# Loads issued one a half, 2 KB rows for x and the output, casts of chunks 2 to 7 on GpSimd, another order of units in the last stage

**Trace summary.** One profiled execution on the slowest core, in us unless ns is written; L12 is line 12 of the kernel. 1 busy time (PEld: TensorE's weight loads), 2 busy tenths in 40 slices (PEclk: granted clock), 3 DMA queues, 4 the chain that ended last, 5 costly groups with the idle time before them and its releaser, 6 DMA issues.

```text
span 195.4 us, 8257 instructions
## 1 busy us (share of the span) xinstructions
PE 163.3 (84%) x3482; PEld 112.8 (58%) x3483; DVE 165.2 (85%) x426; ACT 129.6 (66%) x194; POOL 93.7 (48%) x151
## 2 busy tenths in 40 slices
PE   7678959999999999999899999998986385348990
PEld 2235635876777677587577676786764121014880
DVE  4999870798899899999987989999887999986892
ACT  8459844466947758658568646756366599947970
POOL 3281990556875876676686464525051810005100
PEclk9999995899999999999999999999996579965597
DMA  5933881010110110101101101000000000000266
GB/s 175 304 99 96 243 303 54 3 57 31 33 57 7 56 43 17 57 18 42 57 17 44 59 3 57 32 34 3 3 3 2 0 0 0 3 0 0 84 174 175
DMA packets 12885, 11.95 MB, mean 61 GB/s; under 512 B 1392, under 2 KB 9584, under 8 KB 12848
## 3 DMA queue, kind: packets, MB, share of 16 engines
q1 hardware_dynamic: 12848, 11.42, 18.2%
HBM read 5.51 MB, written 2.10 MB: 39 GB/s over the span
## 4 chain that ended last, share of the span: by engine, by line
PE 46%; DVE 32%; issue 9%; ACT 8%; DMA 2%; ACTq 1%; POOL 1%; DVEq 0%
DVE hmax L1057 9%; PE banks L373 8%; PE banks L340 8%; PE banks L327 7%; PE banks L288 6%; DVE nmx L839 6%; ACT xn L681 4%; PE banks L391 3%; PE banks L307 3%; PE banks L385 3%; PE banks L359 2%; DVE stats L796 2%; DMA res<-in_x 2%; PE banks L296 1%; DVE res L1095 1%
## 5 line engine op out<-in xcount | busy, mean ns | idle before, releaser
L839 DVE TENSOR_REDUCE nmx<-banks 128x16 f32<-128x1024 f32 x32 | 37.7, 1219 | 6.9 <-PE banks L327 6.9
L632 ACT ACTIVATE hidden<-banks 128x1024 f32<-128x1024 f32 x32 | 31.0, 1021 | 11.6 <-PE banks L359 11.6
L373 PEld LDWEIGHTS banks<-v_blk,hidden 128*64 128x64 f32 x960 | 29.2, 138 | 5.8 <-issue 5.8
L373 PE MATMUL banks<-v_blk,hidden 128*64 128x18 f32 x960 | 30.7, 212 | 0.0
L340 PE MATMUL banks<-hidden,rows_k 32*64 32x128 f32 x1024 | 23.5, 285 | 5.3 <-issue 2.3
L340 PEld LDWEIGHTS banks<-hidden,rows_k 32*64 32x64 f32 x1024 | 15.6, 133 | 9.5 <-issue 7.6
L327 PE MATMUL banks<-hidden,rows_q 32*64 32x256 f32 x512 | 18.0, 386 | 1.6 <-DVE rows_q L822 1.2
L664 ACT ACTIVATE hidden<-banks,b1s,s 128x1024 f32<-128x1024 f32 (+1 forms) x17 | 18.1, 1183 | 1.9 <-remote 1.2
L628 ACT ACTIVATE mT<-banks 128x128 bf16<-128x128 f32 x16 | 4.4, 277 | 22.4 <-PE banks L351 22.4
L1057 DVE TENSOR_REDUCE hmax<-hidden 128x1 f32<-128x1024 f32 (+1 forms) x17 | 18.5, 1147 | 0.4 <-ACT hidden L664 0.4
L721 POOL TENSOR_TENSOR by_sink<-turnedk,early_sb 128x512 f32<-128x512 f32 x8 | 10.2, 1273 | 14.9 <-ACT turnedk L566 14.9
(11 more groups left out here) (141 smaller groups left out, 357.7 us busy)
## 6 DMA issues: line engine op xcount, KB each, us to landing
res<-in_x SPq DMA_DIRECT2D x8, 256.0 KB, 6.4
hidden<-in_ctxT SPq DMA_DIRECT2D x8, 256.0 KB, 6.6
hidden<-rows_q SPq DMA_DIRECT2D x30, 64.0 KB, 2.3
hidden<-rows_k SPq DMA_DIRECT2D x28, 64.0 KB, 2.4
out<-res SPq DMA_DIRECT2D x6, 256.0 KB, 2.6
late_sb<-in_late SPq DMA_DIRECT2D x1, 578.0 KB, 8.6
out<-res SPq DMA_DIRECT2D x4, 128.0 KB, 2.2
mid_sb<-in_mid SPq DMA_DIRECT2D x1, 384.5 KB, 6.5
```

What stands on the lines that cost most here:

```text
L373: mm = nc.tensor.matmul(bank[6][e * SEQ:(e + 1) * SEQ, (t * PAIRS + j) * VC:(t * PAIRS + j + 1) * VC], probs[i % 2][:, j // 2, j % 2, t, e ...
L632: nc.scalar.activation(probs[i % 2][:, g:g + 2, :, :, :, :].rearrange("p g s t e q -> p (g s t e q)"), scores[:, g:g + 2, :].rearrange("p ...
L839: nc.vector.tensor_reduce(nmx[i % 2][:, g:g + 2, :].rearrange("p g x -> p (g x)"), scores[:, g:g + 2, :].rearrange("p g (x k) -> p (g x) k ...
```

**Timings so far.**

| what | value |
|---|---|
| time, median of 3 runs | 196.92 us (196.53 to 196.93) |
| the profiled execution | 197.2 us, span 195.4 us |
| PE, DVE, ACT, POOL busy | 163.3, 165.2, 129.6, 93.7 us |
| 13 to 140 us (attention) | PE busy 118.02 of 127.00 us, granted clock 0.97 |
| 157 to 172 us (gelu and maxima) | DVE busy 14.61, ACT 15.00 of 15.00 us, POOL 0.04 |
| 177 to 187 us (last stage) | DVE busy 7.86, ACT 10.00 of 10.00 us |
| largest rates in the page's 40 slices | 243 and 303 GB/s, from 19.5 to 29.3 us |
| first x chunk on the chain | 2.94 us, from 0.72 us |
| 13 maxima in one run on DVE (L1057) | 160.33 to 175.06 us |
| last `finish` ends, span ends | 191.62, 195.4 us |

**Computes.**

```python
def quant(x):                        # per tensor, 127 steps
    scale = max(max(abs(x)), 1e-6) / 127
    return round(x / scale), scale

def qlinear(x, w, b):
    xq, sx = quant(x); wq, sw = quant(w)
    return (xq @ wq.T + b) * (sw * sx)

# x, ctx: 64 sequences x 64 tokens x 128, f32; 16 heads of 8
q, k, v = proj(layernorm(x), Wq, bq), proj(ctx, Wk, bk), proj(ctx, Wv, bv)
q, k = rope(q), rope(k)
x = x + softmax(q @ k.T / sqrt(8)) @ v @ Wo.T + bo
h = gelu(qlinear(layernorm(x), w1, b1))      # w1: 512 x 128, exact gelu
x = x + qlinear(h, w2, b2)                   # w2: 128 x 512
```

**Modification.**

- SyncE issues only x of chunk 2 ahead of the first `place`, then the context of chunk 2 and x of chunk 3. From then on each half issues one load behind its `place`, the late weights in half 9.
- Rows of x and of the output in DRAM are permuted so that the four token rows of one partition lie together, 2 KB.
- x: chunk 0 is scaled and cast on VectorE, chunk 1 scaled on ScalarE and cast on VectorE, chunks 2 to 7 are scaled and cast on GpSimd.
- Last stage: VectorE scales unit 1 too (ScalarE did), GpSimd scales and casts unit 4 (VectorE cast it), and VectorE's order of casts and `finish` calls is another.

```diff
-    BY_DVE = 2
-    H_SCALER = ("dve",) + 3 * ("act",) + ("pool",) + 5 * ("act",)
+    H_SCALER = ("dve", "dve", "act", "act", "pool") + 5 * ("act",)
...
-        x_tiles = x.rearrange("(t p) d -> p t d", p=P)
-        out_tiles = out.rearrange("(t p) d -> p t d", p=P)
+        x_tiles = x.rearrange("(c p t) d -> p c t d", p=P, t=TPC)
+        out_tiles = out.rearrange("(c p t) d -> p c t d", p=P, t=TPC)
...
+        def rounded(u):
+            return sum(H_SCALER[v] != "pool" for v in range(u + 1))
...
-            for c in range(2, 4):
-                load_x(c)
-                load_c(c)
+            load_x(2)
...
             place(Q, 0, (2, 3))
-            for c in range(4, NCH):
-                load_x(c)
-                load_c(c)
-            sp.dma_start(late_sb[:, :], late).then_inc(late_loaded, 16)
+            load_c(2)
+            load_x(3)
             for i in range(NH):
                 n, c = roped_in(i)
                 if c < NCH:
                     place(n, c)
+                later = (i + 7) // 2 if i % 2 else (i + 6) // 2
+                if later < NCH:
+                    if i % 2:
+                        load_x(later)
+                    else:
+                        load_c(later)
+                elif i == 9:
+                    sp.dma_start(late_sb[:, :], late).then_inc(late_loaded, 16)
...
# TensorE
-                pe.wait_ge(q_dve, first + count)
+                pe.wait_ge(q_dve, min(first + count, 2))
+                wait(pe, q_pool, first + count - 2)
...
-                pe.wait_ge(hq_ready, u + 1)
+                if H_SCALER[u] == "pool":
+                    pe.wait_ge(hq_pool, MC)
+                else:
+                    pe.wait_ge(hq_ready, rounded(u))
...
# ScalarE
             nc.scalar.activation(s1[:, :], sx[:, :], ACT.Copy, scale=wscale[:, 0:1]).then_inc(x_scaled, 1)
+            act.wait_ge(scale_step, NH + 2)
+            nc.scalar.activation(x_int[:, 1, :], flat_tiles(xn2, 1), ACT.Copy, scale=inv_x[:, 0:1]).then_inc(z_act, 1)
...
# GpSimd
-            def scale_x(c):
+            def quantize_x(c):
                 pool.wait_ge(xnT_copied, c + 1)
                 nc.gpsimd.tensor_scalar(x_int[:, c, :], flat_tiles(xn2, c), inv_x[:, 0:1], 0.0, ALU.mult,
                                         ALU.add).then_inc(z_pool, 1)
+                pool.wait_ge(z_pool, c - 1)
+                nc.gpsimd.tensor_scalar(xqT[:, c, :], x_int[:, c, :], 1.0, 0.0, ALU.mult, ALU.add).then_inc(q_pool, 1)
             pool.wait_ge(scale_step, NH + 2)
-            for c in range(BY_DVE, NCH):
-                scale_x(c)
-
-            def scale_h(u):
+            pool.wait_ge(q_dve, 1)
+            for c in range(2, NCH):
+                quantize_x(c)
+
+            def quantize_h(u):
                 c = UNITS[u][0]
-                pool.wait_ge(hq_ready, u - 3)
                 for m in range(MC):
-                    nc.gpsimd.tensor_scalar(h_int[:, u % 4, m, unit_tokens(u)], hidden[:, m, c, unit_tokens(u)], inv_h[:, 0:1],
-                                            0.0, ALU.mult, ALU.add).then_inc(zh_pool, 1)
+                    nc.gpsimd.tensor_scalar(x_int[:, m, :], hidden[:, m, c, :], inv_h[:, 0:1], 0.0, ALU.mult,
+                                            ALU.add).then_inc(zh_pool, 1)
+                pool.wait_ge(o_psum, u - 3)
+                for m in range(MC):
+                    pool.wait_ge(zh_pool, m + 1)
+                    nc.gpsimd.tensor_scalar(hq[u % 4][:, m, :], x_int[:, m, :], 1.0, 0.0, ALU.mult, ALU.add).then_inc(hq_pool, 1)
...
# VectorE
-            for c in range(4):
-                round_x(c)
+            dve.wait_ge(xnT_copied, 1)
+            nc.vector.tensor_scalar(x_int[:, 0, :], flat_tiles(xn2, 0), inv_x[:, 0:1], None, ALU.mult).then_inc(z_dve, 1)
+            dve.wait_ge(z_dve, 1)
+            nc.vector.tensor_copy(xqT[:, 0, :], x_int[:, 0, :]).then_inc(q_dve, 1)
+            dve.wait_ge(z_act, 1)
+            nc.vector.tensor_copy(xqT[:, 1, :], x_int[:, 1, :]).then_inc(q_dve, 1)
             for k in range(len(UP)):
                 largest_h(k)
-                if k + 4 < NCH:
-                    round_x(k + 4)
...
             scale_h(0)
             round_h(0)
+            scale_h(1)
+            round_h(1)
             dve.wait_ge(h_step, 2)
-            for u in range(1, len(UNITS)):
-                if H_SCALER[u] == "dve":
-                    scale_h(u)
-                round_h(u)
-                if u > 1:
-                    finish(u - 2)
-            finish(len(UNITS) - 2)
-            finish(len(UNITS) - 1)
+            round_h(2); finish(0); round_h(3); finish(1); finish(2); round_h(5); finish(3)
+            round_h(6); finish(4); finish(5); round_h(7); finish(6); round_h(8); round_h(9)
+            finish(7); finish(8); finish(9)
...
-        "x": x.reshape(-1, P),
+        "x": x.reshape(-1, TPC, P, P).transpose(0, 2, 1, 3).reshape(-1, P),
```

More of the change, by code:

```diff
@@ L176, in build @@
         extremes_found = sem("extremes_found")
-        last_xn2_ready, xnT_psum, xnT_copied, z_dve, z_pool, q_dve = (
-            sem("last_xn2_ready"), sem("xnT_psum"), sem("xnT_copied"), sem("z_dve"), sem("z_pool"), sem("q_dve"))
+        last_xn2_ready, xnT_psum, xnT_copied, z_dve, z_act, z_pool, q_dve, q_pool = (
+            sem("last_xn2_ready"), sem("xnT_psum"), sem("xnT_copied"), sem("z_dve"), sem("z_act"), sem("z_pool"),
+            sem("q_dve"), sem("q_pool"))
         h_psum, h_ready, hmax_part = sem("h_psum"), sem("h_ready"), sem("hmax_part")
@@ L183, in build @@
         zh_pool = sem("zh_pool")
-        zh_dve, zh_act, hq_ready, o_psum, y_ready, y_stored = (
-            sem("zh_dve"), sem("zh_act"), sem("hq_ready"), sem("o_psum"), sem("y_ready"), sem("y_stored"))
-        x_tiles = x.rearrange("(t p) d -> p t d", p=P)
-        out_tiles = out.rearrange("(t p) d -> p t d", p=P)
+        zh_dve, zh_act, hq_ready, hq_pool, o_psum, y_ready, y_stored = (
+            sem("zh_dve"), sem("zh_act"), sem("hq_ready"), sem("hq_pool"), sem("o_psum"), sem("y_ready"), sem("y_stored"))
+        x_tiles = x.rearrange("(c p t) d -> p c t d", p=P, t=TPC)
+        out_tiles = out.rearrange("(c p t) d -> p c t d", p=P, t=TPC)
         block = ctx.enter_context(nc.Block())
@@ L236, in load_x @@
             def load_x(c):
-                sp.dma_start(tiles_of(res, c), tiles_of(x_tiles, c)).then_inc(x_loaded[c], 16)
+                sp.dma_start(tiles_of(res, c), x_tiles[:, c, :, :]).then_inc(x_loaded[c], 16)
             def load_c(c):
@@ L267, in _ @@
                     place(n, c)
+                later = (i + 7) // 2 if i % 2 else (i + 6) // 2
[6 more added lines that the diff above has]
+                    sp.dma_start(late_sb[:, :], late).then_inc(late_loaded, 16)
             for u in range(len(UNITS)):
                 sp.wait_ge(y_ready, u + 1)
-                sp.dma_start(unit_tiles(out_tiles, u), unit_tiles(res, u)).then_inc(y_stored, 16)
+                c, first, count = UNITS[u]
+                sp.dma_start(out_tiles[:, c, first:first + count, :], unit_tiles(res, u)).then_inc(y_stored, 16)
             sp.wait_ge(y_stored, 16 * len(UNITS))
@@ L679, in scale_h @@
                 c = UNITS[u][0]
-                wait(act, hq_ready, u - 3)
+                if u > 3:
+                    act.wait_ge(hq_ready, rounded(u - 4))
                 nc.scalar.activation(h_int[:, u % 4, :, unit_tokens(u)], hidden[:, :, c, unit_tokens(u)], ACT.Copy,
@@ L787, in _ @@
                 if H_SCALER[u] == "pool":
-                    scale_h(u)
+                    quantize_h(u)
         @block.vector
@@ L1084, in round_h @@
                     dve.wait_ge(zh_act, mine)
-                elif H_SCALER[u] == "pool":
-                    dve.wait_ge(zh_pool, MC * mine)
                 else:
@@ L1102, in _ @@
             round_h(0)
+            scale_h(1)
+            round_h(1)
             dve.wait_ge(h_step, 2)
-            for u in range(1, len(UNITS)):
-                if H_SCALER[u] == "dve":
-                    scale_h(u)
-                round_h(u)
-                if u > 1:
-                    finish(u - 2)
-            finish(len(UNITS) - 2)
-            finish(len(UNITS) - 1)
+            round_h(2)
+            finish(0)
+            round_h(3)
+            finish(1)
+            finish(2)
+            round_h(5)
+            finish(3)
+            round_h(6)
+            finish(4)
+            finish(5)
+            round_h(7)
+            finish(6)
+            round_h(8)
+            round_h(9)
+            finish(7)
+            finish(8)
+            finish(9)
 def kernel(**inputs):
@@ L1179 @@
     r = run(nc, [arrays], core_ids=[0])
-    return r.results[0]["out_0"].reshape(shape)
+    return r.results[0]["out_0"].reshape(-1, P, TPC, P).transpose(0, 2, 1, 3).reshape(shape)
```

**Forecast.** The prediction took attention as bound by TensorE, VectorE as last to end in the first layer, and summed 4.0 + 0.3 + 1.4 + 0.5 + 0.1 = 6.3 us: 196.9 - 6.3 = 190.6 us, range 188.4 to 193.8 us.

**After the run.** Faster: a run takes 3.6% less time than it did.

| | before | changed |
|---|---|---|
| time, median of 4 runs | 196.93 us (196.53 to 197.37) | 189.82 us (188.95 to 190.81) |
| ratio | | 0.964, 95% interval 0.9579 to 0.9701 |
| the profiled execution, its span | 197.2, 195.4 us | 190.81, 188.9 us |
| first scores of half 0 | 14.54 us | 14.11 us |
| half 1 (from its scores to those of half 2) | 12.77 us | 7.67 us |

What follows compares the result with a forecast made beforehand.

Steps and rivals of the forecast that it cites:

- The stop comes from instructions late behind the loads, and both it and the slow clock go: Attention, half 1: one load a half removes TensorE's 2.29 us stop and 2.06 us of slowness, 4.35 us, counted as 4.0.
- Ten loads in halves with little slack: Attention: ten loads now fall into halves with little slack, so 4.0 us is counted instead of 4.35.
- The first x chunk is 0.3 us sooner with 2 KB rows: Start of the chain: the first x chunk, 2.94 us there, should arrive about 0.3 us sooner with 2 KB rows.
- The first layer gives 1.4 us: First layer, where VectorE ends last: four casts fewer between the maxima and chunk 1 ready earlier, together about 1.4 us.
- The four casts between the maxima: First layer, VectorE: four casts between the maxima go, 4 x 0.28 = 1.1 us.
- The earlier start: First layer: chunk 1 is ready earlier, which with 1.1 us for four casts makes about 1.4 us.
- GpSimd's passes: First layer: GpSimd's twelve passes, about 0.8 us each, take some 10 us and stay ahead of the gelus.
- The last stage gives 0.5 us: Last stage: ScalarE has about 1.0 us less, VectorE's fast passes slow beside GpSimd; 0.5 us is counted.
- ScalarE's shorter run: Last stage: ScalarE's eight passes take 12.70 us; without unit 1 it has about 1.0 us less.
- a VectorE slowed beside GpSimd: Last stage: VectorE gains a scale, loses a cast, and its fast passes slow beside a GpSimd busy twice as long.
- The last store saves 0.1 us: End of the kernel: the last store may save 0.1 us.

**Why the prediction was right.**

The prediction was 190.6 us in a range of 188.4 to 193.8; the kernel took 189.82 us. **The main cause of the gain is the order of the loads**: put alone into the kernel before, it brought 192.04 us against 197.06, ratio 0.9791 (0.9729 to 0.9853), 5.0 of the 7.1 us of the whole change, by ending a stop of TensorE in the second attention half (half 1) and the slow clock behind it.

- *The stop comes from instructions late behind the loads, and both it and the slow clock go (4.35 us, counted as 4.0).* The mechanism was right. The half went from 12.77 to 7.67 us with the whole change and also to 7.67 us with the order of loads alone. With 2 KB rows alone, the burst kept, it stayed at 12.65 us with a stop of 2.18 us. With eight transfers of 256 KB that no work of that time waits for, put behind the `place` of another half, the half behind it grew from 7.84 to 11.30 us with a stop of 1.71 us inside a group of matmuls that has no wait. A 16 KB packet of the instruction queue came about 2.6 us late in the kernel before, and about 2.2 us late with the added transfers. The Trainium skill, "Runtime: NRT & Kernel Launch", section "Instruction fetch mechanics", says that the sequencer fetches instructions in blocks of 16 KiB through a DMA queue of its own. The trace agrees on the size (28 packets, 0.46 MB). The page calls the cost of crossing a block "mostly hidden"; with 283 GB/s of loads in flight it was not, and the measurement decides.
- *Its size was 5.10 us, not 4.35.* The sum took the idle 2.29 us as the whole loss of the cut group. From the group's start to the turned maximum it was 30.02 - 26.43 = 3.59 us before and 26.63 - 26.00 = 0.63 after, so 2.96 us: the three matmuls left after the stop, at a granted clock of 0.50, took another 0.62 us. Behind it 5.46 became 3.32 us.
- *Ten loads in halves with little slack give back 0.35 us.* In the changed kernel's profile halves 2 to 14 lost 0.44 us, nearly all of it in half 3, where TensorE stopped for 0.76 us on issue, again 2.4 to 2.6 us behind an instruction packet. With the order of loads alone the stop there was 0.21 us and these halves took 100.81 us against 100.80. In the three other profiles with spread loads and no added burst they took 100.74, 100.78 and 101.03 us, with a stop of 0.47 us in half 3 in the last. So the spread loads cost 0 to 0.4 us.
- *The first x chunk is 0.3 us sooner with 2 KB rows.* VectorE started on it at 3.25 us instead of 3.69. But with the order of loads alone, and rows of 512 bytes, it started at 3.41, and in the five other kernels with 2 KB rows at 3.33 to 3.58. How much is the rows' is not settled.
- *The first layer gives 1.4 us.* 24.71 became 23.40 us. Three kernels with the old casts have 24.71 us, and three with the new ones (and no zeros added) 23.40 or 23.41. The size was right, its split was not. The four casts between the maxima, counted at 1.1 us, gave 0.30 us: from the first maximum to the end of the last it was 175.06 - 155.61 = 19.45 us and became 168.93 - 149.78 = 19.15, as VectorE then waited 0.78 us for ScalarE's gelus where it had waited 0.39. The earlier start, counted at 0.3 us, gave 1.01 us (2.65 us from `inv_x` to the first maximum where it was 3.66), since the casts of chunks 2 and 3 had stood ahead of the first maximum too and chunk 1's scale moved to ScalarE. That the two errors cancel is luck. GpSimd's passes took 0.69 us for the scale and 0.62 for the cast, less than the 0.8 assumed, and stayed ahead. The Trainium skill, "SBUF — State Buffer", section "Who interferes with whom", says that VectorE's reductions never contend with GpSimd, while its casts and scales can. The trace agrees: 1,147 ns a maximum with GpSimd at work beside some of them and without.
- *The last stage gives 0.5 us.* **This step failed**: in the profile the stage cost 0.26 us, and with the last stage of before put back alone into the changed kernel the time was 189.57 us (188.76 to 190.13) against 189.82 (188.95 to 190.81), no difference that can be told. The sum set ScalarE's shorter run (11.65 us against 12.70, as forecast) against a VectorE slowed beside GpSimd. That slowing is real (a scale 1.18 us against 0.75, a cast of 1,024 columns 0.80 against about 0.42). What the sum left out is TensorE: its clock was at 0.50 for nearly 9 us of the stage, and once ScalarE did not end last any more, 40 matmuls in 4.45 us held the stage up. With the clock held at 1.00 by matmuls of zeros the new stage took 14.33 us and the median was 188.73 us, while the old stage, at 14.76 us, did not care; so the new split is worth 0.43 us when the clock is up, near the 0.5 counted. How much it gives without the zeros depends on when the clock comes back: 13.88 us in an execution of the kernel with the added burst, whose last stage is the same, where it did so some 2.5 us sooner, 15.02 us in the profiled one. The Trainium skill, "TensorE: Matmul & The Clock Gate", section "What's actually happening", says that the slow level is the default and that activity releases it. The trace agrees: it fell to 0.50 between the last up-projection's end at about 163.6 us and the next matmul at 167.30 us.
- *The last store saves 0.1 us.* From the last `finish` to the end of the span it was 3.78 us and became 3.15. The two profiles with 512-byte rows of the output have 3.78 and 3.41 us, all six with 2 KB rows 2.39 to 3.15. The means, 3.60 and 2.74 us, are 0.86 us apart, so the term was mis-sized by about 0.7 us.
- No term stood for the stretch from half 15 to `inv_x`, which grew by 0.27 us. Over all eight profiles it is 15.36 to 15.95 us, with old and new casts alike; what moves it was not tried.

That the total came so near is partly luck. In the profiles attention gave 4.66 us where 4.0 was counted and the end of the span 0.63 where 0.1 was, while the last stage was 0.76 us and the unnamed stretch 0.27 us too good in the sum, and the other terms were off by 0.13 us at most; so 6.3 us stood against 6.5 us between the spans. The medians lie 7.1 us apart, as the profiled execution of the changed kernel was the slowest of its four.

**What to carry to other kernels.**

A stop of an engine inside a run of instructions with no wait among them is worth a look at what the transfers moved in the microseconds before: an early burst of loads can hold up instructions, and it costs more than its stop when TensorE's clock falls behind it (5.10 us for a stop of 2.29 us here). Issue loads when they are needed, a few at a time, rather than all as soon as the queue is free; here this ended a stop of 2.29 us and gave 5.0 us. When the engine that sets the pace of a stage gets less to do, look up the clock at which TensorE runs there before the gain is booked.

**What the runs showed of the hardware.**

- A burst of 2 MB that no work of that time waits for delayed a 16 KB packet of the instruction queue by about 2.2 us and stopped TensorE for 1.71 us. The burst of 2.6 MB of the kernel before delayed one by about 2.6 us, for a stop of 2.29 us (2.18 us with 2 KB rows, at about half the number of packets). TensorE resumed 2.0 to 2.8 us after the late packet (packet in 26.8 to 27.0 us, work from 29.40, with 2 KB rows from 29.03; in 64.4 to 64.6 us, work from 67.19; in 39.0 to 39.2 us, work from 41.56 in half 3 of the changed kernel).
- VectorE and GpSimd slow each other: GpSimd's scale of 128x512 took 1.13 us (4.53 / 4) beside a busy VectorE and 0.69 us in the first layer; its cast took 0.70 to 0.82 us in the last stage against 0.62. VectorE's scale of 128x1024 took 1.18 us beside GpSimd and 0.75 us without, and also 0.75 us where it began 0.06 us ahead of GpSimd's first pass.
- The same kernel's last stage took 15.02 us in one execution and, in a variant with the same last stage, 13.88 us in another, with the return of the clock some 2.5 us earlier. With the clock at 1.00 all along it took 14.33 us. There TensorE began GpSimd's unit 7.89 us into the stage, against 7.44 us in the run of 13.88 us, and both took 6.44 us from there to the end. GpSimd's casts took 3.28 us against 2.80, beside a VectorE that was busy for 3.00 of 3.28 us against 1.97 of 2.80. That the busier VectorE is the cause is only read from the traces and was not tried apart.
